# Edge tiles of 125 edges instead of 128 in a graph-network layer

### Which function is being tuned?

```python
h = jnp.maximum(_layernorm(x, axis=-1), 0.0)          # x: 12500 x 64
row, col = src, dst                                   # 200000 each
msg = jnp.concatenate([h[row], edge_attr], axis=1)    # 200000 x 128
# _mlp: three relu(h @ w + b), then a layer norm with g, be, then @ wo + bo
msg = _mlp(msg, w1_0, b1_0, w1_1, b1_1, w1_2, b1_2, g1, be1, w1_o, b1_o)
agg = jax.ops.segment_sum(msg, col, num_segments=x.shape[0])
h2 = jnp.concatenate([h, agg, u[batch]], axis=1)      # batch is all zeros
x = x + h + _mlp(h2, w2_0, b2_0, w2_1, b2_1, w2_2, b2_2, g2, be2, w2_o, b2_o)
```

### Which lines change?

A tile holds 125 edges, so 200000 edges are 200 whole groups of 1000 and 1600 gathers. Every operation with edges on the partitions is cut to 125 partitions; those with edges along the row are cut to 500 columns of 512. The statistics steps on all 128 partitions stay, so the last rows of `bn` are cleared once. Chunks are 250 edges.

```diff
+    ROWS = 125
-    GROUP = TILES * P
-    CHUNK = 2 * P
+    GROUP = TILES * ROWS
+    CHUNK = 2 * ROWS
...
-    FULL = E // GROUP
+    FULL = GROUPS - 1
...
             for g in range(2):
-                sp.dma_start(rows[:, g, 1, :, :].rearrange("p (c t) d -> p c (t d)", t=2),
-                             attr_rows(g * GROUP, CPG, P)).then_inc(s_attr[g], 16)
+                sp.dma_start(rows[0:ROWS, g, 1, :, :].rearrange("p (c t) d -> p c (t d)", t=2),
+                             attr_rows(g * GROUP, CPG, ROWS)).then_inc(s_attr[g], 16)
...
                     pool.indirect_dma_start(
-                        out=raw[:, k, j, :], out_offset=None, in_=x,
-                        in_offset=bass.IndirectOffsetOnAxis(ap=idx[:, k, j:j + 1], axis=0)).then_inc(s_gath[k], 16)
+                        out=raw[0:ROWS, k, j, :], out_offset=None, in_=x,
+                        in_offset=bass.IndirectOffsetOnAxis(ap=idx[0:ROWS, k, j:j + 1], axis=0)).then_inc(s_gath[k], 16)
...
-                n = chunks_in(i) * P
+                n = chunks_in(i) * ROWS
...
                     for q in range(raws):
-                        last = nc.vector.bn_stats(bn[:, RAW_T + q, :], raw[:, j, q, :])
+                        last = nc.vector.bn_stats(bn[0:ROWS, RAW_T + q, :], raw[0:ROWS, j, q, :])
...
-                    nc.vector.tensor_tensor(rows[:, j, 0, 0:raws, :], raw[:, j, 0:raws, :],
-                                            st[:, 1, RAW_T:RAW_T + raws].unsqueeze(2).to_broadcast([P, raws, H]),
+                    nc.vector.tensor_tensor(rows[0:ROWS, j, 0, 0:raws, :], raw[0:ROWS, j, 0:raws, :],
+                                            st[0:ROWS, 1, RAW_T:RAW_T + raws].unsqueeze(2).to_broadcast([ROWS, raws, H]),
...
             dve.wait_ge(s_tabc, TABK)
+            dve.memset(bn[ROWS // 32 * 32:P, :, :], 0.0).then_inc(s_bnz, 1)
+            dve.wait_ge(s_bnz, 1)
...
                     for c in range(chunks_in(i)):
-                        last = pe.transpose(ps_ta[:, c * P:(c + 1) * P],
-                                            rows[:, k, 0, 2 * c:2 * c + 2, :].rearrange("p t d -> p (t d)"), ident[:, :])
+                        last = pe.transpose(ps_ta[:, c * ROWS:(c + 1) * ROWS],
+                                            rows[0:ROWS, k, 0, 2 * c:2 * c + 2, :].rearrange("p t d -> p (t d)"),
+                                            ident[0:ROWS, 0:ROWS])
```

More of the change, by code:

```diff
@@ L43, in gnn_layer @@
     GROUPS = 2 * -(-E // (2 * GROUP))
-    FULL = E // GROUP
-    assert FULL == GROUPS - 1 and E % 2 == 0 and GROUPS >= 6
+    FULL = GROUPS - 1
+    assert FULL * GROUP < E <= GROUPS * GROUP and E % CHUNK == 0 and GROUPS >= 6
     CHUNKS = GROUPS * CPG
@@ L99, in gnn_layer @@
         idx = sb("idx", [P, 2, TILES], i32)
-        xT = sb("xT", [P, GROUP])
+        xT = sb("xT", [P, 2 * NODES])
         h0 = sb("h0", [P, NODES])
@@ L174, in gnn_layer @@
         s_norm = sem("s_norm")
+        s_bnz = sem("s_bnz")
         s_attr = [sem("s_attr0"), sem("s_attr1")]
@@ L259, in _ @@
             for g in range(2):
-                sp.dma_start(idx[:, g, :].rearrange("p (c t) -> p c t", t=2),
-                             src[g * GROUP:(g + 1) * GROUP].rearrange("(c p t) -> p c t", p=P, t=2)).then_inc(s_ix[g], 16)
+                sp.dma_start(idx[0:ROWS, g, :].rearrange("p (c t) -> p c t", t=2),
+                             src[g * GROUP:(g + 1) * GROUP].rearrange("(c p t) -> p c t", p=ROWS, t=2)).then_inc(s_ix[g], 16)
             sp.wait_ge(s_natm, 2)
@@ L290, in load_attr @@
                 sp.wait_ge(s_trb, g - 1)
-                sp.dma_start(rows[:, k, 1, :, :].rearrange("p (c t) d -> p c (t d)", t=2),
-                             attr_rows(g * GROUP, CPG, P)).then_inc(s_attr[k], 16)
+                sp.dma_start(rows[0:ROWS, k, 1, :, :].rearrange("p (c t) d -> p c (t d)", t=2),
+                             attr_rows(g * GROUP, CPG, ROWS)).then_inc(s_attr[k], 16)
             def load_x(pieces):
@@ L432, in _ @@
                 b0, b1 = 2 * q, min(2 * q + 2, CBLK)
-                act.activation(tab[:, b0 * P:b1 * P, :].rearrange("p (b c) t -> p b t c", c=P),
-                               ps_tab[n % 7][:, 0:(b1 - b0) * 2 * P].rearrange("p (b t c) -> p b t c", t=2, c=P),
+                act.activation(tab[0:ROWS, b0 * P:b1 * P, :].rearrange("p (b c) t -> p b t c", c=P),
+                               ps_tab[n % 7][0:ROWS, 0:(b1 - b0) * 2 * P].rearrange("p (b t c) -> p b t c", t=2, c=P),
                                ACT.Copy).then_inc(s_tabc, 1)
@@ L441, in edge_iter @@
                     act.wait_ge(s_l2, i)
-                    c = chunks_in(i - 1) * P
+                    c = chunks_in(i - 1) * ROWS
                     act.activation(h2[:, 0:c], ps_l2[:, 0:c], ACT.Relu, bias=bias1[:, 2:3]).then_inc(s_h2, 1)
-                n = chunks_in(i) * P
+                n = chunks_in(i) * ROWS
                 if opens:
@@ L451, in edge_iter @@
                     for q in range(2 * chunks_in(i - 2)):
-                        last = act.activation(cen[:, k, q, 0:H - 1], ps_t2[k][:, q * H:(q + 1) * H - 1], ACT.Identity,
-                                              scale=rstd[:, 1 - k, OUT_T + q:OUT_T + q + 1], bias=shift[:, 1 - k, q:q + 1])
+                        last = act.activation(cen[0:ROWS, k, q, 0:H - 1], ps_t2[k][0:ROWS, q * H:(q + 1) * H - 1], ACT.Identity,
+                                              scale=rstd[0:ROWS, 1 - k, OUT_T + q:OUT_T + q + 1], bias=shift[0:ROWS, 1 - k, q:q + 1])
                     last.then_inc(s_cen, 1)
@@ L462, in edge_iter @@
                     act.wait_ge(s_trb, i + 2)
-                    c = chunks_in(i + 1) * P
+                    c = chunks_in(i + 1) * ROWS
                     act.activation(xT[:, GROUP // 2:GROUP // 2 + c], ps_tb[:, 0:c], ACT.Copy).then_inc(s_xb, 1)
@@ L479, in _ @@
             act.wait_ge(s_trb, 1)
-            act.activation(xT[:, GROUP // 2:GROUP], ps_tb[:, :], ACT.Copy).then_inc(s_xb, 1)
+            act.activation(xT[:, GROUP // 2:GROUP], ps_tb[:, 0:GROUP // 2], ACT.Copy).then_inc(s_xb, 1)
             edge_iter(0, 0, True, False, 0, None, True)
@@ L625, in edge_iter @@
                     dve.wait_ge(s_t2, i)
-                    ps = ps_t2[j][:, :].rearrange("p (q d) -> p q d", d=H)
+                    ps = ps_t2[j][0:ROWS, :].rearrange("p (q d) -> p q d", d=H)
                     for q in range(outs):
-                        last = nc.vector.bn_stats(bn[:, OUT_T + q, :], ps[:, q, :])
+                        last = nc.vector.bn_stats(bn[0:ROWS, OUT_T + q, :], ps[:, q, :])
                 stats = gathered is not None or mid
@@ L635, in edge_iter @@
                     nc.vector.tensor_tensor(
-                        onehot[:, j, 0:outs, :], iota[:, :].unsqueeze(1).to_broadcast([P, outs, WIN]),
-                        dst_tab[:, bass.ds(i * CPG - CPG, chunks_in(i - 1)), :].rearrange("p c t -> p (c t)").unsqueeze(2)
-                        .to_broadcast([P, outs, WIN]), ALU.is_equal).then_inc(s_oh, 1)
+                        onehot[0:ROWS, j, 0:outs, :], iota[0:ROWS, :].unsqueeze(1).to_broadcast([ROWS, outs, WIN]),
+                        dst_tab[0:ROWS, bass.ds(i * CPG - CPG, chunks_in(i - 1)), :].rearrange("p c t -> p (c t)").unsqueeze(2)
+                        .to_broadcast([ROWS, outs, WIN]), ALU.is_equal).then_inc(s_oh, 1)
                 if stats:
@@ L647, in edge_iter @@
                 if stage:
-                    nc.vector.tensor_copy(idx[:, j, :], src_tab[:, bass.ds(i * CPG + 3 * CPG, CPG), :]
+                    nc.vector.tensor_copy(idx[0:ROWS, j, :], src_tab[0:ROWS, bass.ds(i * CPG + 3 * CPG, CPG), :]
                                           .rearrange("p c t -> p (c t)"))
@@ L687, in edge_iter @@
                 if gathered is not None:
-                    nc.vector.scalar_tensor_tensor(rows[:, j, 0, 0:raws, :], rows[:, j, 0, 0:raws, :], 0.0,
-                                                   rstd[:, k, RAW_T:RAW_T + raws].unsqueeze(2).to_broadcast([P, raws, H]),
+                    nc.vector.scalar_tensor_tensor(rows[0:ROWS, j, 0, 0:raws, :], rows[0:ROWS, j, 0, 0:raws, :], 0.0,
+                                                   rstd[0:ROWS, k, RAW_T:RAW_T + raws].unsqueeze(2).to_broadcast([ROWS, raws, H]),
                                                    ALU.max, ALU.mult).then_inc(s_norm, 1)
@@ L824, in _ @@
                         o = (b - 2 * q) * 2 * P + t * P
-                        last = pe.transpose(ps_tab[n % 7][:, o:o + P],
+                        last = pe.transpose(ps_tab[n % 7][0:ROWS, o:o + P],
                                             natf[:, k, b, :].rearrange("c (p t) -> c t p", t=2)[:, t, :], ident[:, :])
@@ L848, in attrs_turned @@
                 for c in range(chunks_in(g)):
-                    last = pe.transpose(ps_tb[:, c * P:(c + 1) * P],
-                                        rows[:, k, 1, 2 * c:2 * c + 2, :].rearrange("p t d -> p (t d)"), ident[:, :])
```

(13 more changed lines are left out.)

### Where does the old version spend its time?

How to read it: one execution, slowest core, us unless ns; L and a number is a source line. 1 busy time by engine, 2 the same in 40 slices (tenths; PEclk the granted TensorE clock), 3 DMA queues, 4 the chain that set the end, 5 groups by cost and what they waited for, 6 DMA issues and landing times.

```text
span 2170.2 us, 34525 instructions
## 1 busy us (share of the span) xinstructions
PE 1633.8 (75%) x7556; PEld 910.8 (42%) x7556; DVE 1315.9 (61%) x7403; ACT 1184.9 (55%) x2873; POOL 1569.5 (72%) x1607
## 2 busy tenths in 40 slices
PE   5777877767777778677776787787777877777587
PEld 3344444434443344344443444444434444443244
DVE  6666666666656555565565555655655556556745
ACT  4556666556565555555555555555555555555443
POOL 7777777777777777777777777777777777777702
PEclk8988888898889888988889888888888888889789
DMA  5211111121112221222222212222222122222001
GB/s 146 55 49 49 50 48 52 48 52 50 49 50 52 52 50 50 52 52 50 50 50 54 50 50 50 54 50 49 50 54 50 50 51 53 50 50 54 22 17 43
DMA packets 163365, 111.39 MB, mean 51 GB/s; under 512 B 30384, under 2 KB 138196, under 8 KB 163348
## 3 DMA queue, kind: packets, MB, share of 16 engines
q0 software_dynamic: 50048, 51.35, 11.2%
q1 hardware_dynamic: 113156, 59.23, 9.4%
q10 hardware_dynamic: 144, 0.63, 0.1%
HBM read 107.89 MB, written 3.20 MB: 51 GB/s over the span
## 4 chain that ended last, share of the span: by engine, by line
POOL 29%; DVE 29%; DMA 19%; issue 17%; PE 4%; ACT 1%; POOLq 0%; SPq 0%; DVEq 0%; ACTq 0%
POOL raw L376 29%; DMA raw<-in_x_dram,idx 18%; DVE bn L628 8%; DVE bn L618 8%; DVE rows L655 5%; DVE st L642 1%; DVE idx L649 1%; DVE st L240 1%; DVE st L643 1%; DVE onehot L635 1%; PE l L955 1%; PE l L962 1%; DVE st L646 1%; PE l L967 1%; PE tb L978 1%
## 5 line engine op out<-in xcount | busy, mean ns | idle before, releaser
L376 POOL DMA_INDIRECT raw<-in_x_dram,idx x1564 | 1534.7, 981 | 499.9 <-issue 446.6
L618 DVE BATCH_NORM_STATS2 bn<-raw 128x6 f32<-128x64 f32 x1564 | 217.3, 212 | 759.1 <-DMA raw<-in_x_dram,idx 758.2
L859 PE MATMUL l<-h,w 128*128 128x512 f32 x392 | 296.4, 847 | 452.7 <-ACT h L474 451.8
L244 ACT ACTIVATE st<-st,eps 128x18 f32<-128x18 f32 (+2 forms) x211 | 65.1, 308 | 496.1 <-DVE st L240 493.3
L859 PEld LDWEIGHTS l<-h,w 128*128 128x128 f32 x392 | 68.7, 220 | 613.9 <-ACT h L474 612.2
L443 ACT ACTIVATE h<-l,w 128x512 f32<-128x512 f32 x196 | 134.5, 686 | 314.0 <-PE l L859 314.0
L874 PE MATMUL l<-xT,w 128*128 128x512 f32 x392 | 271.5, 782 | 0.0
L885 PE MATMUL agg<-onehot,cen 128*64 128x64 f32 x3128 | 224.5, 225 | 23.5 <-ACT cen L452 22.1
L452 ACT ACTIVATE cen<-t2b,shift,rstd 128x63 f32<-128x63 f32 x780 | 239.8, 422 | 2.7 <-DVE shift L684 2.7
L452 ACT ACTIVATE cen<-t2a,shift,rstd 128x63 f32<-128x63 f32 x784 | 241.1, 422 | 0.0
L885 PEld LDWEIGHTS agg<-onehot,cen 128*64 128x64 f32 x3128 | 197.4, 138 | 61.7 <-ACT cen L452 44.1
(11 more groups left out here) (145 smaller groups left out, 2054.8 us busy)
## 6 DMA issues: line engine op xcount, KB each, us to landing
rows<-in_edge_attr_dram SPq DMA_DIRECT2D x195, 256.0 KB, 2.9
raw<-in_x_dram,idx POOLq DMA_INDIRECT x1564
xn<-in_x_dram SPq DMA_DIRECT2D x6, 512.0 KB
out_dram<-res SPq DMA_DIRECT2D x12, 256.0 KB, 2.1
nat<-in_src_dram SPq DMA_DIRECT2D x1, 768.0 KB
nat<-in_dst_dram SPq DMA_DIRECT2D x1, 768.0 KB
w<-in_weights_dram ACTq DMA_DIRECT2D x1, 614.0 KB, 4.2
rows<-in_edge_attr_dram SPq DMA_DIRECT2D x1, 64.0 KB
```

What stands on the lines that cost most here:

```text
L376: pool.indirect_dma_start(out=raw[:, k, j, :], out_offset=None, in_=x, in_offset=bass.IndirectOffsetOnAxis(ap=idx[:, k, j:j + 1], axis=0)) ...
L618: last = nc.vector.bn_stats(bn[:, RAW_T + q, :], raw[:, j, q, :])
L859: pe.matmul(ps_l2[:, 0:m], wl2[:, :], h1[:, 0:m], start=True, stop=True).then_inc(s_l2, 1)
```

### What were the times without the change?

| what | value |
|---|---|
| time, median of 3 runs | 2185.0 us (2183.26 to 2185.27) |
| span of the profiled execution | 2170.2 us |
| GpSimd (POOL) busy | 1569.5 us, 72% |
| TensorE (PE) busy | 1633.8 us, 75% |
| VectorE (DVE) busy | 1315.9 us, 61% |
| ScalarE (ACT) busy | 1184.9 us, 55% |
| queue of the gathers | 50048 packets, 51.35 MB, 11.2% of 16 DMA engines |
| queue of the other loads and stores | 113156 packets, 59.23 MB, 9.4% |

### What was predicted before the run?

The prediction took GpSimd's issue of row gathers as the bound: 2185 us plus 47 us, from 46 us for 36 more gathers, about 1 us of drain and under 1 us of clearing, gave 2232 us, range 2192 to 2275.

### What happened to the run time?

Run time went up by 17.3%.

The changed kernel took 2561.9 us (median of 4 runs, 2560.1 to 2564.3) against 2185.0 us. The ratio is 1.1728, 95% interval 1.1712 to 1.1745: 377 us slower, where 47 us had been forecast.

The account below looks back on a forecast made before the run.

Parts of the forecast that it names:

- the bare spacing of GpSimd's gathers bounds the kernel: Gather loop: GpSimd's gathers follow at a fixed spacing, 0.94 us of work and 0.30 us of issue gap.
- A gather of 125 rows costs GpSimd what one of 128 does: Gather loop: the shorter gather keeps the present 1.285 us each, averaged over a period of eight.
- a row count that splits badly over 16 engines: Gathers' DMA: an irregular row count could land slower or cost more to issue; upper side of the range, 2275 us.
- costlier issue would be paid 1600 times: GpSimd's issue of gathers: each 0.01 us more per gather adds 16 us.
- the two harms: Gathers with a bad split: slower landing has 5 us of slack, costlier issue adds 16 us per 0.01 us.
- 36 more gathers for 46 us: Gather loop: 1564 gathers become 1600, each extra one at 1.285 us, 46 us in all.
- The drain, forecast 1 us longer: End after the gathers: the last group is now whole, which adds about 1 us.
- the forecast of 47 us: Whole kernel: total added time, 2185 + 47 = 2232 us; chance of slower 0.78.
- The release of a buffer has a slack of some 5 us: VectorE's buffer release to GpSimd: sequencer runs about four gathers ahead, so the release does not hold GpSimd back.
- a gather proportional to its rows would be the favourable case: Gather loop: 0.94 us falls by 0.022 us, 1600 times 35 us; change still costs 12 us, the range's lower side.
- Shorter tiles for TensorE and ScalarE: Tile work and transfers: three rows fewer per tile shorten them by 2.3%, all off the path that sets the time.

### Why was the prediction wrong?

The cause. GpSimd sets the pace with its gathers. The gather of 125 rows kept it for 1.212 us and that of 128 for 0.944 us, because 125 = 5 x 25 put the rows on 5 DMA engines with 25 descriptors each, in place of 16 engines with 8. With only the gathers put back to 128 rows, the changed kernel took 2218.1 us in place of 2561.9 us; with only the gathers cut to 125 rows, the kernel before took 2513.6 us in place of 2185.2 us. What counts is the length of the list per engine, not the number of rows: gathers of 120 rows (8 on each of 15 engines) took 0.986 us, gathers of 122 rows (61 on each of 2) 1.670 us. So about 344 of the 377 us lost are this split, and 33 us are all the rest.

- That the bare spacing of GpSimd's gathers bounds the kernel was right in the main. The usual gap of 0.30 us stayed in every kernel tried. Of the 2034.6 us of the loop before, 1564 x 1.25 = 1955 us are bare spacing; some 58 us more were stretched gathers, longer than their median, and 21 us were 13 gaps of 2 us, one before every 112th gather, whose cause is open.
- "A gather of 125 rows costs GpSimd what one of 128 does" was the step that failed. It put at nothing what became the largest term: + 0.268 us on 1600 gathers is 429 us. Some 80 us of that were given back. With 128 rows in the changed kernel, the gathers' work held 1571.0 - 1600 x 0.944 = 60.6 us of stretching (work beyond the median row), with 125 rows 1943.7 - 1600 x 1.212 = 4.5 us; and the idle time fell from 513.6 to 489.9 us, as the gaps of 2 us do not occur with 125 rows. 429 - 56 - 24 = 349 us, against 344 measured.
- The prediction did name a row count that splits badly over 16 engines, and that costlier issue would be paid 1600 times. It set this aside as the upper side of the range, without working out how 125 splits, and gave it 43 us. Its order of the two harms was right: a slower landing mattered little, costlier issue much. How much costlier the issue would be it did not work out.
- 36 more gathers for 46 us: confirmed in kind. With gathers of 128 rows the whole change cost 33 us (ratio 1.0161). The drain, forecast 1 us longer, was 6 to 7 us shorter: from the start of the last gather to the end of the profiled execution it took 133.3 us before, 126.7 us after and 127.7 us with gathers of 128 rows. That takes the forecast of 47 us to about 39 us. The medians give 33 us, the two profiled executions 45 us (2214.8 less 2170.2), as the profiled one of before was a short one; closer than that the record does not decide.
- "The release of a buffer has a slack of some 5 us" was wrong, though it did not decide the outcome. Before, a bare gather comes every 1.25 us, eight take 10.0 us, and the period was 10.28 us. The chain of waits of the kernel before closes into a cycle. VectorE's release of a buffer passes GpSimd's sequencer at 1006.48, a gather begins at 1006.55, the third after that begins at 1010.29 and lands at 1012.72, and VectorE's steps on it end in the next release, 10.27 us after the first:

```profile
1016.75 0.02 POOLq L387
```

  What was read as slack is a part of this cycle, and the gather just before each release is stretched (1.18 us). So VectorE did hold GpSimd back, by about 0.3 us a group. With gathers of 125 rows VectorE's subtraction ends at 1010.50 + 0.68 = 1011.18 us and GpSimd is at its gather of 1010.37 until 1011.58, so the release comes in time; eight gathers take 12.13 us, and the wait is gone.
- That a gather proportional to its rows would be the favourable case was wrong in kind: here fewer rows were dearer, and 124 rows cost 143 us more than 125. Only where the rows stayed on all 16 engines did fewer cost less, 937 ns with 112 rows for 944 ns with 128.
- Shorter tiles for TensorE and ScalarE brought nothing, as forecast, since both idle in each group. One matmul group (L859 before, L864 after) took 1001 ns for 847 ns although it has 500 columns for 512. TensorE had idled longer before this group (699.7 us in all for 452.7), and the granted clock, which goes between 1.2 and 2.4 GHz, had a mean over the run of 0.788 of 2.4 GHz for 0.853. That this is the reason was not tried, and the group is hardly on the chain.

### What carries over to other kernels?

When a gather issued by GpSimd bounds a kernel, choose its row count by how it divides: rows over the largest divisor up to 16 should be small, and of the six counts tried (112 to 128) the two multiples of 16 were best. Padding is cheap beside it: 128 rows with three that nobody reads took 0.944 us where the exact 125 took 1.212 us. A change that tidies sizes (no ragged last group) has to be priced per instruction at the new size before the count of instructions is compared, above all where the profile shows only one size.

### What did the runs show of the hardware?

- All 16 engines get lists of the same length, also those that get no rows: with 125 rows 11 engines got 25 pieces of 4 B each, with 122 rows 14 engines got 61. One more descriptor on each engine costs GpSimd 12.6 to 13.5 ns when some engines are without rows (986 ns with lists of 8, 1212 with 25, 1293 with 31, 1670 with 61), and 7 ns on all 16 (937 ns with 7, 944 with 8). The Trainium skill, "DMA: Bandwidth & Descriptors", section "Anatomy of one DMA — SWDGE (gpsimd) path", calls descriptor generation small and says that many can be emitted before their cost shows. Here it shows at once, as the gathers are back to back: 17 more cost 226 ns on top of a 986 ns gather, and the measurement decides.
- Leaving the split over all 16 engines cost 42 ns at the same length of list (986 ns for 15 x 8 rows, 944 ns for 16 x 8).
- The landing suffered far less than the engines lost: with 125 rows on 5 engines a gather landed 2.9 us (median) after its start, with 120 rows on 15 engines 2.5 us, and with 122 rows on 2 engines 4.0 us.
- VectorE can be held up beside GpSimd's arithmetic. At the end of the gather loop one VectorE operation that otherwise takes 0.67 us took 12.59 us, beside GpSimd's additions to `xn`. The timeline of the kernel after, 2430 to 2500 us:

```profile
2436.95 15.88 POOL L412 TENSOR_TENSOR xn<-xn,bo_all 128x512 f32<-128x512 f32 x13
...
2440.80 12.59 DVE L637 TENSOR_TENSOR onehot<-iota,dst_tab 125x512 f32<-125x512 f32 x1
2453.31 0.18 DVE L644 TENSOR_TENSOR st<-bn 128x18 f32<-128x18 f32 x1
```

It ends within 0.6 us of the last of those additions. In the kernel before, beside the same additions, an operation of 0.18 us took 16.44 us:

```profile
2037.44 16.44 DVE L240 SCALAR_TENSOR_TENSOR st<-st 128x18 f32<-128x18 f32 x1
2037.97 15.87 POOL L410 TENSOR_TENSOR xn<-xn,bo_all 128x512 f32<-128x512 f32 x13
```

This does not explain the shorter end after the loop: the held operation ended 17.0 us after the start of the last gather before, 17.7 us after the change. The end is shorter behind it: from there to the first matmul of the node steps 24.6 us for 27.2, and from that matmul to the end 84.4 us for 89.1, for reasons not looked into. What is shared between GpSimd and VectorE was not tried.
